# Gate and up as three one-pass products of rounded parts and rests, with the weights split on POOL

**Profiler page.** How to read it: one execution, slowest core, us unless ns; L and a number is a source line. 1 busy time by engine, 2 the same in 40 slices (tenths; PEclk the granted TensorE clock), 3 DMA queues, 4 the chain that set the end, 5 groups by cost and what they waited for, 6 DMA issues and landing times.

```text
span 330.9 us, 5545 instructions
## 1 busy us (share of the span) xinstructions
PE 223.8 (68%) x1454; PEld 163.6 (49%) x1454; DVE 184.9 (56%) x626; ACT 192.2 (58%) x730; POOL 132.2 (40%) x163
## 2 busy tenths in 40 slices
PE   2696675832588665865867579998999999991000
PEld 1454344622355444643545347786778777770000
DVE  4176496527576596584766964656343433440770
ACT  1399698644688698696886583333334333332570
POOL 3214213056164452742514123626586334442262
PEclk9996596585785595767765657999999999996555
DMA  4899999943231000000000130111222121002722
GB/s 131 264 338 307 258 255 247 231 139 61 1 36 1 25 10 0 34 1 10 25 0 28 41 76 26 36 54 49 74 53 67 41 62 35 32 19 78 179 64 63
DMA packets 47926, 28.55 MB, mean 86 GB/s; under 512 B 8653, under 2 KB 46728, under 8 KB 47896
## 3 DMA queue, kind: packets, MB, share of 16 engines
q1 hardware_dynamic: 45334, 23.93, 31.4%
q0 software_dynamic: 2272, 4.27, 3.9%
q10 hardware_dynamic: 290, 0.00, 0.0%
HBM read 13.61 MB, written 15.03 MB: 87 GB/s over the span
## 4 chain that ended last, share of the span: by engine, by line
PE 41%; DMA 17%; DVE 15%; ACT 13%; SPq 5%; issue 5%; POOL 2%; POOLq 0%; DVEq 0%
DMA xs<-pad_rows 15%; PE psum L457 14%; ACT psum L601 9%; PE psum L396 7%; PE psum L474 7%; DVE neg_max L746 6%; PE psum L465 4%; SPq L310 2%; PE psum L361 2%; PE psum L423 2%; PE psum L381 2%; ACT q_head L591 2%; DVE moe L1033 1%; PE psum L450 1%; SPq L293 1%
## 5 line engine op out<-in xcount | busy, mean ns | idle before, releaser
L601 ACT ACTIVATE psum<-psum,neg_max 128x256 f32<-128x256 f32 x256 | 115.8, 469 | 35.0 <-DVE neg_max L746 34.9
L746 DVE TENSOR_REDUCE neg_max<-psum 128x2 f32<-128x512 f32 x128 | 80.5, 681 | 47.4 <-PE psum L396 47.4
L396 PE MATMUL psum<-k_all,q_head 32*128 32x256 f32 x512 | 70.2, 557 | 18.2 <-ACT psum L601 16.7
L396 PEld LDWEIGHTS psum<-k_all,q_head 32*128 32x128 f32 x512 | 42.7, 262 | 36.7 <-ACT psum L601 25.6
L601 ACT ACTIVATION_READ_ACCUMULATOR psum<-psum,neg_max 128x1 f32 x256 | 58.6, 229 | 0.0
L1084 POOL DMA_INDIRECT xs<-rows,pos_u x32 | 32.1, 1002 | 66.4 <-DVE pos_u L820 42.1
L457 PE MATMUL psum<-w_gu,xtT 128*128 x156 | 54.4, 472 | 5.0 <-DVE h_sb L904 3.6
L1128 POOL DMA_INDIRECT ys<-y_rows,xt x39 | 38.0, 974 | 43.1 <-ACT y_rows L628 35.8
L904 DVE TENSOR_TENSOR h_sb<-psum,silu 128x342 f32<-128x342 f32 x39 | 20.0, 514 | 52.1 <-ACT silu L623 52.1
L623 ACT ACTIVATE silu<-psum 128x342 f32<-128x342 f32 x39 | 17.8, 456 | 45.1 <-PE psum L457 45.1
L457 PEld LDWEIGHTS psum<-w_gu,xtT 128*128 128x128 f32 x156 | 27.5, 197 | 15.1 <-issue 7.8
(11 more groups left out here) (160 smaller groups left out, 293.2 us busy)
## 6 DMA issues: line engine op xcount, KB each, us to landing
xs<-pad_rows SPq DMA_DIRECT2D x1, 9042.0 KB, 49.7
xt<-xs SPq DMA_DIRECT2D x39, 66.0 KB, 1.9
y_in<-ys SPq DMA_DIRECT2D x8, 256.0 KB, 4.7
w_gu<-in_wg SPq DMA_DIRECT2D x1, 1368.0 KB, 7.5
w_gu<-in_w SPq DMA_DIRECT2D x1, 1368.0 KB, 10.8
w_drop<-in_wg SPq DMA_DIRECT2D x1, 1368.0 KB, 14.8
w_drop<-in_w SPq DMA_DIRECT2D x1, 1368.0 KB, 15.7
w_sb<-in_w SPq DMA_DIRECT2D x1, 1368.0 KB
```

The costliest lines, as they stand in the source:

```text
L396: last = nc.tensor.matmul(pair_banks(n)[:, i, half * L:(half + 1) * L], q_head[group, s % 2, 2 * jp + half, t * 128:(t + 1) * 128], k_all[ ...
L601: last = nc.scalar.activation(scores, scores, ACT.Exp, bias=neg_max[:, s % 2, 2 * p + i, half:half + 1], accum_out=row_sum[:, s % 2, at:at ...
L746: nc.vector.tensor_reduce(neg_max[:, s % 2, 2 * p + i, :], pair_banks(n)[:, i, :].rearrange("p (h m) -> p h m", h=2), AX.X, ALU.max, negat ...
```

**Old kernel.**

| | us |
|---|---|
| Median of 3 runs (329.55 to 329.85) | 329.56 |
| Profiled execution, its own time | 332.77 |
| Profiled execution, its span | 330.9 |
| TensorE (PE) busy, products | 223.8 (68%) |
| ACT busy | 192.2 (58%) |
| DVE busy | 184.9 (56%) |
| POOL busy | 132.2 (40%) |

**Reference program.**

```python
x = x + _layernorm(_L0_attn_ref(_layernorm(x), w_in, b_in, w_out, b_out))
x = x + _layernorm(_L0_ffn_ref(_layernorm(x), centroid, Wg, bg, W1, b1, W2, b2))
# attention: 16 heads of 8; opt = einsum('blmh,blhd->blhd', softmax(q k / sqrt(8)), v)
# feed-forward, E = 8 experts, K = 2 picked per row by distance to the centroids, H = 342:
for e in range(E):
    h = silu(xs @ Wg[e] + bg[e]) * (xs @ W1[e] + b1[e])
    out = out + we[:, e:e + 1] * (h @ W2[e] + b2[e])
```

**Patch.** Each operand of gate and up is held as a rounded part and a rest, both of type float32r: `w_hi` and `xtT_hi` are the values rounded, `w_drop` (whose folded content is no longer needed) and `xtT_lo` are what rounding left. One fp32 product becomes three float32r products into the same bank: hi by hi, hi by the weights' rest, rest by hi. ScalarE writes `xtT_hi` in the place of `xtT`, and VectorE subtracts it from the bank to get `xtT_lo`, once more per tile. POOL splits the 16 weight matrices, four at the end of each of stages 4 to 7, by a copy and a subtraction. PE waits for all splits before the loop, where it waited for the folds. The two outputs at the end are written in place, and one more buffer is filled at the start.

```diff
             def transpose_xt(i):
                 pe.wait_ge(xt_in[i % XBUF], 16 * (i // XBUF + 1))
-                need(pe, xtT_ready, i)
+                need(pe, xtT_lo_ready, 0 if i < 2 else i)
...
             def gate_up(i, e):
-                pe.wait_ge(xtT_ready, i + 1)
+                pe.wait_ge(xtT_lo_ready, i + 1)
                 need(pe, h_ready, i - 1)
                 for m in range(2):
-                    last = nc.tensor.matmul(bank_gu(i, m), xtT[:, i % 3, :], w_gu[:, m, bass.ds(e, 1), :],
-                                            start=True, stop=True)
+                    nc.tensor.matmul(bank_gu(i, m), xtT_hi[:, i % 3, :], w_hi[:, m, bass.ds(e, 1), :], start=True, stop=False)
+                    nc.tensor.matmul(bank_gu(i, m), xtT_hi[:, i % 3, :], w_drop[:, m, bass.ds(e, 1), :].bitcast(fp32r), start=False,
+                                     stop=False)
+                    last = nc.tensor.matmul(bank_gu(i, m), xtT_lo[:, i % 3, :], w_hi[:, m, bass.ds(e, 1), :],
+                                            start=False, stop=True)
                 last.then_inc(gu_ps, 1)
...
-            pe.wait_ge(folded, NF)
-            pe.wait_ge(gu_bias_here, NF * 16)
+            pe.wait_ge(w_lo_done, NF)
             pe.wait_ge(w2_here, 2 * 16)
...
+            def rest_of_xtT(i):
+                dve.wait_ge(xtT_ready, max(i + 1, 2))
+                need(dve, gu_ps, i - 2)
+                nc.vector.tensor_tensor(xtT_lo[0:KEEP, i % 3, :], bank_xtT(i)[0:KEEP, 0:128],
+                                        xtT_hi[0:KEEP, i % 3, :].bitcast(fp32), ALU.subtract).then_inc(xtT_lo_ready, 1)
...
             for i in range(TILES + 1):
                 if i < TILES:
                     hidden(i)
+                if i + 2 < TILES:
+                    rest_of_xtT(i + 2)
                 if i >= 1:
                     evacuate_hT(i - 1)
...
                 for f in range(folds_to(s - 1), folds_to(s)):
                     fold(f)
+                for f in range(splits_to(s - 1), splits_to(s) if s < NB else 0):
+                    split(f)
...
+            def splits_to(s):
+
+                return max(4 * (s - 3), 0)
+
+            def split(f):
+
+                if f == 0:
+                    pool.wait_ge(gu_bias_here, NF * 16)
+                pool.wait_ge(folded, f + 1)
+                w, hi, lo = w_gu[:, f % 2, f // 2, :], w_hi[:, f % 2, f // 2, :], w_drop[:, f % 2, f // 2, :].bitcast(fp32r)
+                nc.gpsimd.tensor_copy(hi, w).then_inc(w_hi_done, 1)
+                pool.wait_ge(w_hi_done, f + 1)
+                nc.gpsimd.tensor_tensor(lo, w, hi.bitcast(fp32), ALU.subtract).then_inc(w_lo_done, 1)
```

More of the change, by code:

```diff
@@ L14, in sandwich_layer @@
     fp32, bf16, u32, i32 = mybir.dt.float32, mybir.dt.bfloat16, mybir.dt.uint32, mybir.dt.int32
+    fp32r = mybir.dt.float32r
     ALU, ACT, AX = mybir.AluOpType, mybir.ActivationFunctionType, mybir.AxisListType
@@ L35, in sandwich_layer @@
     NOWHERE = 2 * TOK
-    FILLS = 10
+    FILLS = 11
     KEEP = D - 1
@@ L80, in sandwich_layer @@
         w_gu = sb("w_gu", [128, 2, E, H])
+        w_hi = sb("w_hi", [128, 2, E, H], fp32r)
         w2_sb = sb("w2_sb", [HP + 1, E, HC, D])
@@ L152, in sandwich_layer @@
         xt = sb("xt", [128, XBUF, ROW])
-        xtT = sb("xtT", [128, 3, 128])
+        xtT_hi = sb("xtT_hi", [128, 3, 128], fp32r)
+        xtT_lo = sb("xtT_lo", [128, 3, 128], fp32r)
         silu = sb("silu", [128, 2, H])
@@ L169, in sandwich_layer @@
         y_mix = sb("y_mix", [128, NT, D])
-        moe = sb("moe", [128, NT, D])
+        moe = y_mix
         moe_n = sb("moe_n", [128, NT, D])
@@ L174, in sandwich_layer @@
         shift = sb("shift", [128, NT])
-        out_sb = sb("out_sb", [128, NT, D])
+        out_sb = moe_n
         xs = nc.dram_tensor("xs", [ROWS, ROW], fp32)
@@ L186, in bank_xtT @@
         def bank_xtT(i):
-            return bank_a if i < 2 else psum[:, 4, :]
+            return bank_a[:, 128 * i:] if i < 2 else psum[:, 4, :]
         def pair_banks(n):
@@ L265, in sandwich_layer @@
         xtT_ready = sem("xtT_ready")
+        xtT_lo_ready = sem("xtT_lo_ready")
+        w_hi_done = sem("w_hi_done")
+        w_lo_done = sem("w_lo_done")
         gu_ps = sem("gu_ps")
@@ L505, in slot @@
                     if s == NB - 1:
-                        pe.wait_ge(xtT_ready, 2)
+                        pe.wait_ge(xtT_lo_ready, 2)
                         project_v(s)
@@ L615, in evacuate_xtT @@
             def evacuate_xtT(i):
-                act.wait_ge(xtT_ps, i + 1)
+                act.wait_ge(xtT_ps, max(i + 1, 2))
                 need(act, gu_ps, i - 2)
-                nc.scalar.activation(xtT[0:KEEP, i % 3, :], bank_xtT(i)[0:KEEP, 0:128], ACT.Copy).then_inc(xtT_ready, 1)
+                nc.scalar.activation(xtT_hi[0:KEEP, i % 3, :], bank_xtT(i)[0:KEEP, 0:128], ACT.Copy).then_inc(xtT_ready, 1)
             def gate_silu(i):
@@ L940, in slot @@
                     second_table_base()
+                if p == 7 and s == NB - 1:
+                    rest_of_xtT(0)
+                    rest_of_xtT(1)
             input_stats(0)
@@ L1139, in _ @@
             nc.gpsimd.memset(ones_b[:, :], 1.0).then_inc(fills, 1)
-            nc.gpsimd.memset(xtT[:, :, :], 1.0).then_inc(fills, 1)
+            nc.gpsimd.memset(xtT_hi[:, :, :].bitcast(fp32), 1.0).then_inc(fills, 1)
+            nc.gpsimd.memset(xtT_lo[:, :, :].bitcast(fp32), 0.0).then_inc(fills, 1)
             nc.gpsimd.iota(before_i[:, :], [[1, 128]], base=0, channel_multiplier=-1).then_inc(pool_iota, 1)
```

**Estimate beforehand.** TensorE was taken to bound the 39-tile expert loop, through the chain of waits. Late roots, PE's wait and the loop gain summed to 329.6 + 10.3 + 10.8 - 10.5 = 340.2 us, 340.5 with the fill; range 332 to 353.

**Outcome.** New time over old: 1.060, so slower.

The changed kernel takes 349.39 us (median of 4 runs, 348.64 to 349.91) where the kernel before takes 329.56 us: a ratio of 1.060 with a 95% interval of 1.058 to 1.063, 19.8 us slower. The profiled execution took 348.64 us, its span is 346.8 us.

What follows compares the result with a forecast made beforehand.

Steps and rivals of the forecast that it cites:

- A split takes 1.45 us, four 5.8 us: On POOL: a copy and a subtraction per weight matrix, estimated at 1.45 us for one split and 5.8 us for four.
- The splits make POOL's square roots for the attention's norm late: Attention, stages 5 to 7: splits ahead of POOL's roots delay VectorE and ScalarE about 4.8, 4.5 and 1 us, 10.3 together.
- PE waits for the last splits, 10.8 us: Before the expert loop: PE waits for the last four splits, then loads expert numbers (0.6 us); 10.8 us more.
- The loop gains 10.5 us: Expert loop, 39 tiles: six half-cost passes save 0.29 us per tile, 11.3 us in all, taken as 10.5 us.
- VectorE's added subtraction may hold back the transposes of h: Expert loop: one more subtraction per tile before VectorE's copy of hT may delay the next transposes; gain lowered to 10.5 us.
- The way to a faster kernel, 328.4 us: Attention's buffers swallow the late roots, only the last wait remains, the loop gains 12 us: 328.4 us; faster had chance 0.07.
- The fear that a rounded pass costs as much as an fp32 record: Gate and up: at full fp32 pass cost the loop loses 0.57 us per tile, kernel over 370 us; no separate chance.
- The added fill at the start: At the kernel's start: one more buffer fill raises the forecast from 340.2 to 340.5 us.

**Why the prediction was right on the side and the cause, and short by 9 us.**

The main cause of the 19.8 us is the place of the weight splits in POOL's program, behind the sends (POOL's scatters of a sequence's rows) of stages 4 to 7. With the splits moved in front of the sends, where POOL idles, and nothing else changed, the kernel took 329.57 us, the time of the kernel before; with the splits kept and the fp32 products put back it took 352.17 us. Even in the better place the change gains nothing: a loop shorter by 4.2 us stood against 1.24 us of slower attention and 1.28 us between the last sends and gate and up, and the rest is not accounted for.

- *A split takes 1.45 us, four 5.8 us.* Right: 0.47 us of copy and 0.91 us of subtraction, 5.6 us for four.
- *The splits make POOL's square roots for the attention's norm late, at 4.8, 4.5 and 1 us in stages 5, 6 and 7.* The mechanism held for the first two: VectorE waited 3.70 us for the root and ScalarE 3.84 us for the row maxima behind it, and the stages came out 4.29 and 3.83 us longer. For the third the sum was near but the reason wrong. That root was not late; the stage lost 2.45 us because the small operations of the first table on VectorE were held up while POOL split (an operation on eight numbers 0.87 us in place of 0.15). With POOL quiet at that point they took 0.15 us again, and the ones that then met the splits grew instead (0.22 to 0.92 us). The prediction had no term for that. The three together were predicted at 10.3 us and measured at 10.6 us, and that they agree so well is luck: the first two came out 1.2 us short, and the unforeseen slowing in the third made up for it.
- *PE waits for the last splits, 10.8 us.* The mechanism held. From the last sends to gate and up it measured 11.94 us more than before. The extra microsecond is the load of the first expert numbers: predicted 0.6 us, it took 1.98 us with nothing beside it. With only the last four splits moved ahead of the sends the kernel took 339.45 us, 9.9 us less.
- *The loop gains 10.5 us.* This is the term that was mis-sized: it gained 3.67 us. Three things were missing. One float32r pass does not take half of an fp32 record of 0.29 us but 0.157 us, so a tile gains 0.21 us and not 0.29, which takes 3 us off. The pause at each load of four expert numbers grew from 0.83 to about 1.25 us as the tiles became shorter, which takes off another 3 us; with the experts fixed when the program is built, the tiles from the 13th on gained the whole 0.21 us, against 0.09 us with the loads. And the first eleven tiles gained 0.5 us in place of 2.1; VectorE has the last sequence's norms to do between them, but no run tested that this is why. The row of the chain showed four records of 1.15 us, but the "issue" of 0.56 us before every fourth tile stood in the same chain, and the prediction did not ask what it would do when the work around it shrinks.
- *VectorE's added subtraction may hold back the transposes of h.* In the steady tiles it did not: the period is 2.05 us, with PE's records back to back and the subtraction in each (0.28 us). Only with the experts fixed did it hold PE once, for 1.61 us, where VectorE makes the second table.
- *The way to a faster kernel, 328.4 us*, in which the attention swallows the late roots, did not happen: with only the last four splits moved ahead of the sends, so that PE hardly waited for them, the late roots and the slow stage 7 still left 339.45 us. *The fear that a rounded pass costs as much as an fp32 record* did not come true either: 0.157 against 0.29 us.

Put together with the measured terms: 329.6 + 10.6 + 11.9 - 3.7 = 348.4 us, against 349.39 us measured. The added fill at the start took 0.36 us on POOL (0.3 us predicted); what else makes up the last microsecond is not known.

Why the pause grows stays open. PE's records per tile rise from 14 to 16 while their time falls, so less of the load may be hidden behind work already issued; no run varied the two apart.

**What to carry to other kernels.**

An engine with a low busy share can still be the worst place for extra work: what counts is what stands next in its program and who waits for that. Look for the idle stretch of the right length and put the work in front of the wait that ends it, not behind; here the same 16 splits cost 19.8 us more in one place than in the other. And a gain per tile is only worth its multiple if the pauses between the tiles don't grow: read the period of a whole group, pause included, not that of a tile.

**What the runs showed of the hardware.**

While POOL ran its copies and subtractions in SBUF, some of VectorE's TENSOR_TENSOR and TENSOR_SCALAR operations on SBUF were held up to 0.87 to 0.92 us, though they handle 8 to 160 numbers, while its TENSOR_REDUCE kept 0.21 and 0.30 us. The longest are about as long as one POOL subtraction (0.91 us), and one that started 0.06 us behind such a subtraction ended 0.02 us behind it, as if one waits for the other to end. POOL's own copy took 0.64 and 0.56 us there in place of 0.47. The Trainium skill, on the page "SBUF — State Buffer", section "SBUF: two separate sides", says that the two engines share one pair of ports, which one of them holds for a whole instruction, and that only VectorE operations in a 2-port mode want it, or those with two inputs in SBUF while POOL's operation reads SBUF. By that rule the reductions, with one input, stay free unless they run in such a mode, and the trace agrees (0.21 us before and after for the reduction of 64 numbers to 8, and 0.87 in place of 0.15 us for an operation with two inputs). Which mode the TENSOR_SCALAR operations ran in no trace shows.

A float32r product of 342 columns on 128 rows took 0.157 us at the full granted clock, against 0.29 us for each of the two records of an fp32 product; in the first tiles, at a granted clock of 0.50, the starts were 0.285 us apart (217.32, 217.60, 217.89 us). One pass at the full clock is thus 377 cycles of 2.4 GHz for 342 columns, and at 1.2 GHz it is 342. What the 35 further cycles are at the higher clock is open; the records of the weight load in front of each pass last 0.19 us there, longer than the 0.157 us between two passes.
